# A two-layer graph network: the last 512 nodes between the layers in a block of their own, on VectorE

## The diff under test

The last two sets no longer use TensorE. The block of layer 1 now ends with the issue of the loads of their sums, `end_phase` (clearing and barrier) follows at once, and a new block computes the sets on DVE in SBUF, with `x + bias` and `x + beta` formed ahead of the barrier. The two stores are still issued in order by ScalarE, each after the one before has landed. At the end of the new block there is no `end_phase`. The helpers used by both blocks get the engine as an argument and are otherwise as they were.

```diff
                 for f in range(LAST):
-                    load_sums(last_homes[f], 1 + f, "m_sums_in")
-                merge_exp(final, 1, 1 + LAST)
-                guess(1, 1 + LAST, "m_a", final.times(1, 1))
-                for f in range(LAST):
-                    merge_scale(final, 1 + f)
-                guess(1, 1 + LAST, "m_b", final.times(1, 1))
-                for f in range(LAST):
-                    merge_out(final, 1 + f, last_homes[f], f)
...
+                    load_sums(act, last_homes[f], 1 + f, "last_sums_in")
...
                 sweep(pe, groups, step, spans)
-                for f in range(LAST):
-                    merge_combine(final, 1 + f, f)
-                for f in range(LAST):
-                    merge_residual(final, 1 + f, f)
...
                 sweep(v, groups, step, spans)
-                merge_in(final, 1, 1 + LAST)
-                merge_weigh(final, 1, 1 + LAST)
-                last_stats("m_a")
-                merge_root(final, 1, 1 + LAST, "m_a")
+                v.wait_ge(S("last_rows_in"), 48 * LAST)
                 for f in range(LAST):
-                    merge_gamma(final, 1 + f, f)
-                last_stats("m_b")
-                merge_root(final, 1, 1 + LAST, "m_b")
+                    v.tensor_tensor(in_two(piece(1 + f, at_norm)), in_two(piece(1 + f, at_x)), two(bias), ALU.add)
+                for f in range(LAST):
+                    v.tensor_tensor(in_two(piece(1 + f, at_out)), in_two(piece(1 + f, at_x)), two(beta), ALU.add)
+
+        end_phase("last_rows_in", "last_sums_in", "x1_out", *[f"src_in1{s}" for s in range(BACK)])
...
+        with nc.Block() as block:
...
+            @block.scalar
+            def _(act):
+                span = [act.alloc_register(f"act0l_{n}") for n in ("start", "count")]
+                act.load(span, homes[:, spots:spots + 2])
+                act.wait_ge(S("last_exp_in"), 1)
+                raise_pair(act, 1, 1 + LAST).then_inc(S("last_exp"), 1)
+                guess(act, 1, 1 + LAST, "last_a", 1)
+                guess(act, 1, 1 + LAST, "last_b", 1)
+                for f in range(LAST):
+                    wait_alone(act, act_waits, S("last_made"), 1 + f)
+                    wait_alone(act, act_waits, S("x1_out"), 16 * (spots - LAST + 1 + f))
+                    act.dma_start(at_rows(x1_table, act, act_last[f], D), piece(1 + f, at_out)).then_inc(S("x1_out"), 16)
+                wait_alone(act, act_waits, S("x1_out"), 16 * spots + 16)
...
+            @block.vector
+            def _(v):
+                last = Chain(v, S("last_chain"))
+
+                def inverse_root(tag, after):
+                    for k, b in last_pieces():
+                        ins = v.bn_stats(stat_of(k, b)[:, 0:6], row_of(k, after, b))
+                    ins.then_inc(S(f"{tag}_stats"), 1)
+                    variances(v, 1, 1 + LAST, tag, 1)
+                    st = stats_at(1, 1 + LAST)
+                    v.wait_ge(S(f"{tag}_guess"), 1)
+                    last.link(v.tensor_tensor(st[:, :, :, 11], st[:, :, :, 9], st[:, :, :, 9], ALU.mult))
+                    last.link(v.scalar_tensor_tensor(st[:, :, :, 11], st[:, :, :, 11], -0.5, st[:, :, :, 8], ALU.mult, ALU.mult))
+                    last.link(v.scalar_tensor_tensor(st[:, :, :, 9], st[:, :, :, 11], 1.5, st[:, :, :, 9], ALU.add, ALU.mult))
+
+                v.wait_ge(S("last_sums_in"), 16 * LAST)
+                weights_in(v, 1, 1 + LAST, last.link).then_inc(S("last_exp_in"), 1)
+                v.wait_ge(S("last_exp"), 1)
+                weights_out(v, 1, 1 + LAST, last.link)
+                for k in range(1, LAST):
+                    weighted(v, k)
+                last.link(weighted(v, LAST))
+                last.link(v.tensor_tensor(of_last(at_agg), of_last(at_agg), of_last(at_self), ALU.add))
+                last.link(v.tensor_tensor(of_last(at_agg), of_last(at_agg), of_last(at_norm), ALU.add))
+                inverse_root("last_a", at_agg)
+                for k, b in last_pieces():
+                    ins = v.scalar_tensor_tensor(row_of(k, at_self, b), row_of(k, at_agg, b), stat_of(k, b)[:, 6:7],
+                                                 gamma[:, :], ALU.subtract, ALU.mult)
+                last.link(ins)
+                for k, b in last_pieces():
+                    ins = v.scalar_tensor_tensor(row_of(k, at_agg, b), row_of(k, at_self, b), stat_of(k, b)[:, 9:10],
+                                                 row_of(k, at_out, b), ALU.mult, ALU.add)
+                last.link(ins)
+                inverse_root("last_b", at_agg)
+                for k, b in last_pieces():
+                    ins = v.tensor_scalar(row_of(k, at_out, b), row_of(k, at_agg, b), stat_of(k, b)[:, 6:7],
+                                          stat_of(k, b)[:, 9:10], ALU.subtract, ALU.mult)
+                    if b == 1:
+                        ins.then_inc(S("last_made"), 1)
...
-        end_phase(*[f"src_in1{s}" for s in range(BACK)])
```

More of the change, by code:

```diff
@@ L581, in merge_of, with left_over @@
             return Group(g.j, (g.c - 1) // U, 1)
-        final = Group(None, groups // U, 1)
+        act_last = []
         neigh_t = xr[:, :, :].rearrange("p b d -> p (b d)")
         clear = -(-((blocks + 1) * P) // (groups // U))
-        def left_over(eng, tag, body, left, size):
-            span = [eng.alloc_register(f"{tag}_start"), eng.alloc_register(f"{tag}_count")]
+        def left_over(eng, tag, body, left, size, span=None):
             n, n16 = eng.alloc_register(f"{tag}_n"), eng.alloc_register(f"{tag}_n16")
-            eng.load(span, left)
+            if span is None:
+                span = [eng.alloc_register(f"{tag}_start"), eng.alloc_register(f"{tag}_count")]
+                eng.load(span, left)
             eng.reg_mov(n16, 16)
@@ L599, in left_over, with add_up, combine, residual @@
             further_windows(eng, n, span, one_window)
+        def add_up(pe, bank, parts):
+            for k, part in enumerate(parts):
+                ins = pe.matmul(bank, ident[:, :], part, start=(k == 0), stop=(k == len(parts) - 1))
+            return ins
+        def combine(pe, k):
+            return add_up(pe, in_two(sum_bank[k]), [in_two(piece(k, at_x)), two(bias), in_two(piece(k, at_agg)),
+                                                in_two(piece(k, at_self))])
+        def residual(pe, k):
+            return add_up(pe, in_two(out_of_bank[k]), [in_two(piece(k, at_x)), two(beta), in_two(piece(k, at_norm))])
@@ new lines, in load_sums, with raise_pair, scaled @@
+        def load_sums(act, start, k, landed):
+            act.dma_start(piece(k, at_sums, 2 * WC), at_rows(sums_table, act, start, WC)).then_inc(S(landed), 16)
+        def raise_pair(act, k0, k1):
+            both = msets[:, k0:k1, at_pair:at_pair + 4 * H]
+            return act.activation(both, both, ACT.Exp)
+        def scaled(act, k, of, bank):
+            st = piece(k, at_stat, 24).rearrange("p (b s) -> p b s", b=2)
+            for b in range(2):
+                ins = act.activation(in_two(of)[:, b, :], in_two(bank)[:, b, :], ACT.Identity,
+                                     bias=st[:, b, 10:11], scale=st[:, b, 9:10])
+            return ins
@@ new lines, in guess, with weights_in @@
+        def guess(act, k0, k1, tag, n):
+            st = stats_at(k0, k1)
+            act.wait_ge(S(f"{tag}_var_eps"), n)
+            act.activation(st[:, :, :, 11], st[:, :, :, 8], ACT.Ln).then_inc(S(f"{tag}_log"), 1)
+            act.wait_ge(S(f"{tag}_log"), n)
+            act.activation(st[:, :, :, 9], st[:, :, :, 11], ACT.Exp, scale=-0.5).then_inc(S(f"{tag}_guess"), 1)
+        def weights_in(v, k0, k1, link):
+            su, pair = sums_of(k0, k1), pair_of_weights(k0, k1)
+            n = k1 - k0
+            den = su[:, :, :, 0:H * HC].rearrange("p f b (h k) -> p f b h k", k=HC)[:, :, :, :, C]
+            by_node = lambda t: t.rearrange("p f (b h) -> p f b h", b=2)
+            tmp, own, self_ = msets[:, k0:k1, at_tmp:at_tmp + 2 * H], pair[:, :, 0, :], pair[:, :, 1, :]
+            link(v.tensor_scalar(by_node(tmp), den, 0.0, -BIG, ALU.is_le, ALU.mult))
+            link(v.tensor_tensor(by_node(own), su[:, :, :, H * HC:WC], by_node(tmp), ALU.add))
+            link(v.tensor_tensor(tmp, own, self_, ALU.max))
+            return v.tensor_tensor(pair, pair, tmp.unsqueeze(2).to_broadcast([P, n, 2, 2 * H]), ALU.subtract)
@@ new lines, in weights_out @@
+        def weights_out(v, k0, k1, link):
+            su, pair = sums_of(k0, k1), pair_of_weights(k0, k1)
+            n = k1 - k0
+            den = su[:, :, :, 0:H * HC].rearrange("p f b (h k) -> p f b h k", k=HC)[:, :, :, :, C]
+            by_node = lambda t: t.rearrange("p f (b h) -> p f b h", b=2)
+            tmp, own, self_ = msets[:, k0:k1, at_tmp:at_tmp + 2 * H], pair[:, :, 0, :], pair[:, :, 1, :]
+            link(v.tensor_tensor(by_node(tmp), den, by_node(own), ALU.mult))
+            link(v.tensor_tensor(tmp, tmp, self_, ALU.add))
```

(167 more changed lines are left out.)

86 lines of the change are left out of this document (removed).

## What the kernel has to compute

```python
def _L0_gnn_ref(x, edge_index, W_l, W_r, att, bias, ln_gamma, ln_beta):
    ...                       # a self loop is added to every node
    h = xl[src] + xr[dst]
    e = einsum('ehc,hc->eh', leaky_relu(h, 0.2), att)
    p = exp(e - segment_max(e, dst)[dst])
    alpha = p / segment_sum(p, dst)[dst]
    out = segment_sum(alpha[:, :, None] * xl[src], dst).reshape(N, HID) + bias
    out = out + x
    return (out - mean) * rsqrt(var + 1e-05) * ln_gamma + ln_beta
def _L1_gnn_ref(node_feat, edge_feat, src, dst, W1, b1, W2, b2):
    neigh = segment_sum(node_feat[src] + edge_feat, dst)
    h = (2.0 * node_feat + neigh) @ W1 + b1
    h = where(h > 0, h, 0.01 * h)
    return h @ W2 + b2
x = layernorm(x + _L0_gnn_ref(x, ...))      # no gamma, no beta
x = layernorm(x + _L1_gnn_ref(x, ...))
```

## Where the time went without the edit

| | us |
|---|---|
| median of three runs | 4108.92 |
| the profiled execution's own time | 4106.96 |
| its span | 4105.1 |
| GpSimd busy | 2973.1 (72%) |
| TensorE busy | 3053.1 (74%) |
| DVE busy | 2097.3 (51%) |
| ScalarE busy | 1603.1 (39%) |
| gathers of layer 2 on the chain that ended last | 35% of the span |

### Profiler output for the unedited kernel

How to read it: one execution, slowest core, us unless ns; L and a number is a source line. 1 busy time by engine, 2 the same in 40 slices (tenths; PEclk the granted TensorE clock), 3 DMA queues, 4 the chain that set the end, 5 groups by cost and what they waited for, 6 DMA issues and landing times. The chain is left out here.

```text
span 4105.1 us, 80469 instructions
## 1 busy us (share of the span) xinstructions
PE 3053.1 (74%) x19294; PEld 2549.5 (62%) x19295; DVE 2097.3 (51%) x8176; ACT 1603.1 (39%) x3447; POOL 2973.1 (72%) x3194
## 2 busy tenths in 40 slices
PE   6788888888888888888846666666666666666665
PEld 4566666666666666666636566666656656666655
DVE  6577777777777777777743222222222222222222
ACT  4456565565556555555512212121121212111211
POOL 1777777777777777777737777777777777777776
PEclk9899999999999999999978888888888788888888
DMA  6745554555455555555544444444444444444443
GB/s 202 195 135 136 135 138 133 134 133 139 131 135 135 136 133 133 140 131 135 133 75 123 123 117 117 118 121 118 117 120 119 117 119 121 117 117 117 123 117 83
DMA packets 459582, 525.88 MB, mean 128 GB/s; under 512 B 199115, under 2 KB 359287, under 8 KB 459551
## 3 DMA queue, kind: packets, MB, share of 16 engines
q1 hardware_dynamic: 266498, 268.35, 21.7%
q0 software_dynamic: 100352, 208.93, 21.5%
q10 hardware_dynamic: 92701, 48.23, 4.0%
HBM read 471.23 MB, written 53.95 MB: 128 GB/s over the span
## 5 line engine op out<-in xcount | busy, mean ns | idle before, releaser
L1447 POOL DMA_INDIRECT rows<-x_table,src_idx x1568 | 1480.4, 944 | 538.3 <-issue 538.3
L672 POOL DMA_INDIRECT rows<-xl_table,src_idx x1568 | 1481.8, 945 | 489.2 <-issue 462.1
L746 PE MATMUL pA<-wmsg,edge_of 128*128 128x136 f32 x3136 | 408.0, 283 | 132.5 <-DVE edge_of L1158 131.6
L1461 PE MATMUL pA<-edge_of,dst_row 128*128 128x128 f32 x1568 | 307.3, 376 | 236.8 <-DMA rows<-x_table,src_idx 225.6
L746 PEld LDWEIGHTS pA<-wmsg,edge_of 128*128 128x128 f32 x3136 | 381.6, 190 | 143.5 <-issue 140.8
L912 ACT ACTIVATE relu_h<-ph 128x512 f32<-128x512 f32 x392 | 231.1, 597 | 599.2 <-PE ph L704 591.9
L1533 ACT ACTIVATE relu_h<-ph,b 128x128 f32<-128x128 f32 x196 | 72.0, 367 | 974.2 <-PE ph L1497 896.4
L1461 PEld LDWEIGHTS pA<-edge_of,dst_row 128*128 128x128 f32 x1568 | 286.4, 282 | 252.1 <-issue 251.4
L1461 PE MATMUL pT<-node_of,dst_row 128*128 128x128 f32 x1568 | 293.5, 364 | 166.2 <-DMA rows<-x_table,src_idx 149.9
L704 PE MATMUL ph<-node_of,xr_win 128*128 128x512 f32 x784 | 403.0, 639 | 11.3 <-issue 10.3
L966 ACT ACTIVATE node_of<-dst_row,first_node 128x1024 f32<-128x1024 int32 x196 | 406.5, 2074 | 2.3 <-DVE first_node L1075 2.3
(11 more groups left out here) (174 smaller groups left out, 5448.8 us busy)
## 6 DMA issues: line engine op xcount, KB each, us to landing
dst_row<-in_dst SPq DMA_DIRECT2D x196, 513.0 KB
dst_row<-in_edge_attr SPq DMA_DIRECT2D x195, 512.0 KB
rows<-xl_table,src_idx POOLq DMA_INDIRECT x1568
rows<-x_table,src_idx POOLq DMA_INDIRECT x1568
sums_table<-win ACTq DMA_DIRECT2D x196, 68.0 KB
xr_win<-xr_table SPq DMA_DIRECT2D x196, 64.0 KB
relu_h<-x_table SPq DMA_DIRECT2D x196, 64.0 KB
out_x<-relu_h ACTq DMA_DIRECT2D x196, 64.0 KB
```

Of the source, the lines that this page charges most:

```text
L672: pool.indirect_dma_start(rows[s][:, t, 0:DW], None, xl_table[:, :], bass.IndirectOffsetOnAxis(ap=src_idx[s][:, t:t + 1], axis=0))\
L746: ins = pe.matmul(pA[k][:, 0:WC], edge_of[k][:, t, :], w[:, t, :], start=(t == 0), stop=(t == T - 1))
L1447: pool.indirect_dma_start(rows[s][:, t, 0:D], None, x1_table[:, :], bass.IndirectOffsetOnAxis(ap=src_idx[s][:, t:t + 1], axis=0))\
L1461: ins = pe.matmul(bank, m[:, t, :], one_hot[:, t, :], start=(k == 0 and t == 0), stop=(k == 1 and t == T - 1))
```

## Forecast, written ahead of the run

Layer 2 was taken to be paced by GpSimd's gathers, so a shorter gap between the layers comes off the whole time: 8.5 - 1.6 + 1 = 7.9 us less, 4101 us, within 4092 to 4111.

## Timing with the edit

The kernel needs nearly the same time, 0.3% less.

The changed kernel takes 4096.59 us (median of 11 runs, 4094.6 to 4097.9) against 4105.68 us for the kernel before beside it (11 runs, 4103.52 to 4119.86). By the medians that is 9.1 us or 0.22% less. The ratio of the two is put at 0.997, with a 95% interval of 0.9962 to 0.9978, that is 9.0 to 15.6 us less: a gain clear of the noise, smaller than the 0.5% at which the forecast drew its lines.

The account below looks back on a forecast made before the run.

Parts of the forecast that it names:

- a sum of three terms: Gap between the layers: 8.5 us less for the computation, 1.6 lost at the new boundary, 1 less at the end.
- All gain through the gap: GpSimd's last layer 1 gather to first layer 2 gather: all of the 7.9 us gain expected there, no change outside.
- The other outcome that the prediction named: Start of layer 2: boundary costs full 8.8 us, TensorE's low clock another 5 us; about 4111 us, no chance of its own.
- The computation, 8.5 us less: Last 512 nodes, DVE's start to second store's issue: about 14.7 us on DVE instead of 23.2.
- row operations: New DVE chain, ahead of the first store: two sets of four row operations, 1.8 us.
- the half set ahead of the first store: New DVE chain, just ahead of the first store: half of the last set of row operations, 0.5 us.
- The two additions: New DVE chain, after the weighted terms: two 512-wide additions, 1.4 us, at about twice a 256-wide operation's 0.42 us.
- the rounds of statistics and root: New DVE chain, after the additions: two rounds of statistics and root, 2.6 us each.
- the 3.20 us that DVE waited for TensorE: Old chain's rounds of statistics and root: this 3.20 us wait was expected to go in the new chain.
- The boundary beside the loads, 1.6 us lost: Clearing and barrier between the loads' issue and DVE: 4 us, of which the loads hide 2.4, so 1.6 us lost.
- the 4 us allowed for the boundary: From 2095.4 us, after the loads' issue: 4 us for clearing and barrier; an earlier boundary left DVE idle 8.81 us.
- The end, 1 us less: Second store to GpSimd's first gather: without clearing and one barrier, about 1 us of the 5.6 saved.

## Looking back

### Why the prediction was right, and which of its terms were off

The prediction said 4101 us within 4092 to 4111, 7.9 us less by a sum of three terms, and no change outside the gap between GpSimd's last gather of layer 1 and its first of layer 2. Measured were 4096.59 us and 9.1 us less, by medians, with a ratio of 0.997 (0.9962 to 0.9978). The mechanism and the range held; each of the three terms was off in size. The computation gained 1.0 us less than forecast, the boundary beside the loads cost nothing where 1.6 us were allowed, and the end gained 1.2 us more, so the misses in part made up for each other. Of the 4.4 us by which the measured time lies below the forecast one, 3.2 come from the starting point: 4108.92 us by three runs, 4105.68 by eleven. And the range was so wide that no change at all would have lain in it too. What bears the forecast out is the stretches of the trace.

**The main cause.** The last 512 nodes are normalized on DVE in SBUF, without turns through TensorE, PSUM and ScalarE. From DVE's first operation to the end of the second store's issue the trace shows 23.57 us before and 16.04 us after, 7.53 of the 9.22 us by which the gap shrank. With the new computation alone, the boundary left as before, the stretch is 16.01 us and the kernel takes 0.9975 of the time of before (0.9966 to 0.9985). With the new boundary alone, the computation left as before, the ratio is 0.9996 (0.9987 to 1.0005), and the two differ by 9.1 us.

Not all of the 7.53 us is turns. TensorE's low clock was 3.39 of them, the turns at the high clock some 2.8, and 0.4 a shorter form of the two roots. Some 0.9 came, by the timelines, from the order of waits at the output: ScalarE had waited for the first store's landing before it scaled the second set, and now that set is scaled before this wait. No run changed that order alone.

**All gain through the gap: held.** GpSimd issues its 3,136 gathers at the same pace (busy 2973.1 and 2973.5 us), and its gap went from 60.62 to 51.40 us. Up to the gap the traces show 2066.04 and 2065.18 us, behind it 1978.44 and 1977.12; whether these 2.2 us outside the gap are scatter, two executions can't tell. The other outcome that the prediction named, 5 us lost to a cold start of layer 2, didn't come: in its first 10 us the granted clock was 0.50 both before and after.

**The computation, 8.5 us less: 7.5.** The prediction priced the new chain on DVE step by step. The step that was mis-sized is the row operations, two sets of four at 1.8 us or 0.22 us each: four operations of 128 elements with a scalar per partition took 1.14 us and the next set began 1.17 us after, so two sets cost 2.35 us; and the half set ahead of the first store, with the signal, cost 0.93 us (2110.28 to 2111.21) and not 0.5. The two additions took 1.45 us (1.4 forecast, though twice the 0.42 us of a 256-wide operation, from which it was said to come, gives 1.7 for two), the rounds of statistics and root 2.73 us each (2.6). The first store came 13.7 us after DVE's start, not 12.6.

**What the prediction left out: the clock.** It took out the 3.20 us that DVE waited for TensorE, without asking what made them long. That left the sum alone, as the stretch of before was taken as measured, but not what can be learned from it. In part it was TensorE's clock: 0.72 granted over the stretch, that is partly at 1.2 and partly at 2.4 GHz, after some 9 us without a product. With unused products put into the kernel before, so that TensorE stood idle for 3.73 us ahead of its part and not for 9.09, the granted clock was 0.95 and the stretch 20.18 us: 3.39 us of the 7.53 were the clock and 4.14 were not. The longest of DVE's waits for TensorE went from 3.20 to 1.42 us. With the old computation behind the new boundary the clock was 0.63 and the stretch 25.56 us, so what the new computation is worth depends on TensorE's clock, 4.1 to 9.5 us over these traces. The Trainium skill states (TensorE: Matmul & The Clock Gate, Part 1) that an idle array falls to 1.2 GHz and a busy one is granted 2.4. The traces agree: the first two products of 256 columns took 1.22 us together after the idle time, and 0.70 us with TensorE kept busy.

**The boundary beside the loads, 1.6 us lost: at most 0.5.** From the start of the loads' issue to DVE's first operation it was 3.22 us in each of the four traces with the new boundary there, with the barrier as releaser. Without that boundary the landing ended the wait: 3.32 us in the kernel before, 2.72 with the new computation alone, 4.17 in the kernel before with TensorE kept busy. So the barrier costs 0.5 us against the earliest landing and, by comparison, nothing against the later two. The mis-sized step is the 4 us allowed for the boundary from the end of the loads' issue, after an earlier boundary at which DVE stood idle for 8.81 us: it took 2.33 us (2095.17 to 2097.50). Put behind the landing, the same boundary lengthened the stretch to 5.08 us. The Trainium skill's advice to issue a DMA early and let other work run while it lands (DMA: Bandwidth & Descriptors, Rules for kernel authors) is what happens here, and is worth 1.86 us by this trace.

**The end, 1 us less: 2.24.** From the end of the second store's issue to the first gather, 5.28 us became 3.04. A clearing and barrier put back there gave 4.51 us, so this boundary is 1.47 of it. Another 0.52 us is a thing of the diff that the prediction didn't read: ScalarE now loads the start and count of the left-over loop at the head of the block instead of behind the last store; moved back, the stretch was 3.56 us. The last 0.25 us stays open; the boundary of before had more semaphores to clear than the one put back, which no run priced.

### What to carry to other kernels

Where every engine waits for a short chain, count the turns between engines before the arithmetic: here DVE did 3.4 us more work and the chain became 7.5 us shorter. Look at TensorE's granted clock there too: the same path took 23.57 and 25.56 us with TensorE idle for 9 us ahead of it and 20.18 with it kept busy, so a price read from a busy stretch of the same kernel can be too low. Look where the waits for stores stand: scaling the second set ahead of such a wait took some 0.9 us off the way between the two stores here. Put a boundary that can't be avoided beside a DMA that is in flight, and load registers that a loop needs later ahead of the last wait, which gave 0.52 us here.

### What the runs showed of the hardware

- A DVE operation of 128 f32 elements in SBUF with one scalar per partition took 347 ns, and one with two such scalars 340 ns; the tensor-tensor addition of 512 elements took 692 ns and of 256 some 420 ns. A quarter of the elements thus cost half of the time, though by another operation. The Trainium skill (VectorE: DVE Perf Modes, The TRN2 errata) gives an addition in f32 as (N + 151) / 0.96 ns, 691 for 512, which the trace bears out.
- Clearing and barrier of all engines cost 1.47 us at the end of the new block. Between the blocks DVE began 2.33 us after the end of the loads' issue, and with the boundary behind the landing some 2.4 us after the landing. Moving it beside the loads saved 1.86 us.
- With the old computation, the first two 256-wide products after 3.9 us of idle time on TensorE took 0.70 us in one trace and 1.22 us in another.
- The same two loads of the sums reached DVE between 2.72 and 4.17 us after the start of their issue, in three kernels where the landing ended the wait.
- ScalarE's load of two registers behind the last store cost 0.52 us.
